# Output projection with the attention results as the stationary operand, normalised and stored by eight groups

## The chip, the cores and the metric

One Trainium2 chip, all 8 cores. Each core computes 2 of the 16 heads of a cross-attention block on its own; nothing is exchanged between cores. The metric is the device time in microseconds of the slowest core. Inputs and outputs are f32.

## The reference

Per head the reference takes 8 of the 64 rows of `x` and 16 of the 128 rows of `h = concat(mem, x)` and reshapes their projections, so that a head of a batch entry becomes a 64 x 64 query and a 128 x 64 key and value block:

```python
q = (x @ w_q).reshape(b, nh, seg_len, d)
k = (h @ w_k).reshape(b, nh, total, d)
v = (h @ w_v).reshape(b, nh, total, d)
r = (R[-total:] @ w_r).reshape(1, nh, total, d)
ac = jnp.einsum('bhid,bhjd->bhij', q + u1, k)
bd = jnp.einsum('bhid,bhjd->bhij', q + u2, r)      # then shifted along j by i
p = jax.nn.softmax(s, axis=-1)                     # s = (ac + bd) / 8, causal
att = (p @ v).reshape(b, seg_len, nh * d)
out = att @ mlp_w
y = out + x
return (y - mu) / jnp.sqrt(var + 1e-05) * ln_gamma + ln_beta
```

b is 128, the model width 128, `mlp_w` is 1024 x 128. A core returns 8 rows of 128 values for each of the 128 batch entries, four rows per head: one row is 16 blocks (a = 0 to 15) of 64 attention values, times `mlp_w`.

## The kernel before

The two heads of a core run one after the other (n = 0, then n = 1, called the last head). A head has 128 batch entries, taken as 64 pairs (entry p and entry 64 + p, called halves z = 0 and 1, on SBUF partitions 0 to 63 and 64 to 127) in 16 groups of 4 pairs. The program of every engine is a loop over slots i; in slot i the engines handle scores, position add, shift and exponentials of group i, row sums and the probabilities' weighting of group i - 2, the transposes of group i - 3 and the values (p @ v, into `att`) of group i - 4. Slots 16 to 21 of a head also start groups 0 to 5 of the next head, so a head's own slots are 6 to 21. Each engine works strictly in the order written.

Beside this run "jobs": products on TensorE into a ring of four PSUM banks, and the copy out of each bank by ScalarE (`ON_ACT`) or VectorE (`ON_DVE`). In the first head's slots these are the second head's projections (`tokens`, `fold`, `pos`, `val`, `key`, `query`). SP's queue issues every DMA, also in slot order: the stores of `pos_out` and `val_out` to DRAM, and two slots ahead of their use the loads `pos_in` (L438) and `val_in` (L447).

The output projection is the jobs `part` and `out`:
- `part_products` (L862, matmuls at L875): `mlp` is stationary (64 x 128, one half z of the partitions), `att` is moving, 8 groups at a time in 128 columns (pair, row). 16 blocks a are summed in PSUM; each half z has its own bank. An f32 matmul is two instructions. In the first head this is done at slots 12 and 20, all 16 blocks at once.
- In the last head the parts are groups 0 to 7, 8 to 11 and 12 to 15 (`LAST_PARTS`). Parts of four groups use 64 moving columns and `mlp` in two column halves. The first part runs in four steps in slots 12 to 15, the second in slots 16 to 19, the third in slot 20 at once, after the values of group 15.
- ScalarE copies each part to `outT` (L578), which has the model index on the partitions.
- `out` at slot 21: four 128x128 transposes of `outT` (L961), then VectorE adds the residual, which SP loaded into `y[n]` in slot 10 (L459): one add of 128x512 (L716), batch entry on the partitions.
- `output_statistics` (L730; bn_stats L735, bn_aggr L740, variance + eps L744), GpSimd's power -0.5 of 128x4 (L542) and `normalise` (scaling by gamma L753, by rstd plus beta L761), each for four rows. For the first head this stands in slot 18 of the last head (`NORM_SLOT`), for the last head behind its loop. The stores are at L480 (first head, one of 256 KB) and L490 (last head, two of 128 KB).

Of the kernel before, what the change touches and what calls it, by code (L numbers as in the profile page):

```python
# [6 lines left out]
def xattn_program(nc, x, h, mask, w_q, w_k, w_v, w_r, mlp_w, u1, u2, R, gamma, beta, out):  # L7
# [14 lines left out]
    GP = 4  # L22
    GROUPS = PAIRS // GP
    PARTS = ((0, 8), (8, 8))
    LAST_PARTS = ((0, 8), (8, 4), (12, 4))
# [19 lines left out]
    OUT_SLOT = GROUPS + LAG_V + 1  # L45
    SUMS_LAG = 2
    NORM_SLOT = GROUPS + SUMS_LAG
# [8 lines left out]
    OUT = [("out", 0)]  # L56

# [32 lines left out]
    def part_jobs(q):  # L90
        return [("part", (q, z)) for z in range(2)]

    def head_slots(last):
# [18 lines left out]
    ON_ACT = ("tokens", "fold", "val", "key", "part")  # L112
    ON_DVE = ("tokens", "fold", "pos", "val_dve", "query", "out")
# [14 lines left out]
    def part_place(n, g):  # L128

        q = next(q for q in PARTS if q[0] <= g < sum(q))  # L130
        return order_of(block_of(n)).index(part_jobs(q)[-1])
# [14 lines left out]
    assert BODY_JOBS % RING == 0  # L146
# [10 lines left out]
    def bank_of(n, at):  # L157
        return ((-PRO_JOBS if n < 0 else 0) + at) % RING
# [19 lines left out]
    with ExitStack() as ctx:  # L178
# [25 lines left out]
        power = sb("power", [128, XR])  # L204
# [26 lines left out]
        outT = sb("outT", [128, XR * MODEL])  # L231
        y = [sb(f"y{n}", [128, XR * MODEL]) for n in range(NH)]
        stats, mean_var = sb("stats", [128, XR, 6]), sb("mean_var", [128, XR, 2])
        rstd = sb("rstd", [128, XR])
# [119 lines left out]
        def att_part(q, z, a):  # L354

            return att[HALF * z:HALF * (z + 1), a, GP * XR * q[0]:GP * XR * sum(q)]
# [13 lines left out]
        def part_cols(q, z):  # L370

            return outT[:, :].rearrange("m (s z p) -> m s z p", s=XR, z=2)[:, :, z, GP * q[0]:GP * sum(q)]

        def part_bank(ps, q):

            return ps[:, 0:GP * XR * q[1]].rearrange("m (p s) -> m p s", s=XR)

        def y_rows(n, first, count):
            return y[n][:, first * MODEL:(first + count) * MODEL].rearrange("b (s m) -> b s m", m=MODEL)
# [8 lines left out]
        def _(sp):  # L388
# [59 lines left out]

            def block_program(n, only=None):
                slots = block_of(n)  # L450
                for i, jobs in numbered_block(n):
# [6 lines left out]
                    if n >= 0 and i == FIRST + 4:  # L458
                        sp.dma_start(y[n][:, :], rows(x_rows, n, XR * MODEL)).then_inc(res_loaded, 16)  # L459
# [17 lines left out]
                    if n > 0 and i == NORM_SLOT + 1:  # L477

                        sp.wait_ge(rows_done, n * XR)
                        sp.dma_start(out[:, (n - 1) * XR:n * XR, :], y_rows(n - 1, 0, XR)).then_inc(out_stored, 16)  # L480
# [5 lines left out]
            for half in range(2):  # L486
                first = half * XR // 2

                sp.wait_ge(rows_done, (NH - 1) * XR + first + XR // 2)
                sp.dma_start(out[:, (NH - 1) * XR + first:(NH - 1) * XR + first + XR // 2, :],  # L490
                             y_rows(NH - 1, first, XR // 2)).then_inc(out_stored, 16)

            sp.wait_ge(out_stored, 16 * (NH + 1))

        @block.gpsimd
        def _(pool):
# [41 lines left out]
            def row_rstd(n):  # L538


                pool.wait_ge(variance_done, n + 1)
                nc.gpsimd.tensor_tensor(rstd[:, :], rstd[:, :], power[:, :], ALU.pow).then_inc(rstd_done, 1)  # L542
# [19 lines left out]
        def _(act):  # L562
            def copy_jobs(n, slots, jobs):

                for at, bank, kind, what in jobs:
# [11 lines left out]
                    if kind == "part":  # L577
                        last = nc.scalar.activation(part_cols(*what), part_bank(ps, what[0]).rearrange("m p s -> m s p"), ACT.Copy)  # L578
# [91 lines left out]
        def _(dve):  # L670
# [9 lines left out]
            def copy_jobs(n, slots, jobs):  # L680

                for at, bank, kind, what in jobs:
# [47 lines left out]
            def output_statistics(n):  # L730


                dve.wait_ge(job_dve, dve_before(n) + count(block_of(n), ON_DVE))
                for s in range(XR):
                    last_stats = nc.vector.bn_stats(stats[:, s, :], y[n][:, s * MODEL:(s + 1) * MODEL])  # L735
                last_stats.then_inc(stats_done, 1)

                dve.wait_ge(stats_done, n + 1)
                for s in range(XR):
                    last_aggr = nc.vector.bn_aggr(mean_var[:, s, :], stats[:, s, :])  # L740
                last_aggr.then_inc(aggr_done, 1)

                dve.wait_ge(aggr_done, n + 1)
# [50 lines left out]
            def block_program(n, only=None):  # L794
# [312 lines left out]
```

## Time and profile before

| | |
|---|---|
| runs | 219.46, 222.65, 234.39 us; median 222.65 |
| profiled execution | 217.71 us |
| its slowest core's span | 215.9 us (the cores: 212.0 to 215.9) |
| mean granted TensorE clock | 0.954 to 0.994 |
| TensorE busy | 192.6 us, 89% of the span |
| weight loads | 159.8 us, 74% |
| VectorE | 143.7 us, 67% |
| ScalarE | 123.7 us, 57% |
| GpSimd | 58.0 us, 27% |
| chain that ended last | TensorE 70%, issue 8%, DMA 7%, ScalarE 5%, VectorE 3% |

The span runs from the first to the last instruction of a core. Busy times overlap between engines; weight loads (PEld) run beside matmuls (PE). A duration of TensorE is that of a pipelined instruction, so the spacing of many in a row is less than one's duration. "x64" in a row of the timeline merges 64 instructions, and its time runs from the first start to the last end. "[1.11 <-...]" is the engine's idle time before the row and what ended it.

### The profile page before, as it was taken

Reading aid. Unit: us, or ns where it says so; the run is one execution under the profiler, and the core shown is the slowest. Engines: PE = TensorE matmul, PEld = TensorE weight load, DVE = VectorE, ACT = ScalarE, POOL = GpSimd, SP = SyncE. Lnnn points to the kernel's source line nnn. Section 1 sums busy time; section 2 is a strip of 40 time slices with the busy share of each in tenths; the row PEclk is TensorE's granted clock in tenths of the full one; section 3 lists DMA queues with packets and bytes.
Section 4 is the critical chain, followed back from the end, with each engine's and each line's share of the span. In section 5 each row is a group of like instructions: output and inputs, shape, how many; then the busy total and the mean of one; then the engine's idle time right before and its main releaser. Section 6 shows DMA issues by size and latency. Waiting matters only on the chain.

```text
span 215.9 us, 6890 instructions; the slowest of 8 cores (212.0 to 215.9 us)
## 1 busy us (share of the span) xinstructions
PE 192.6 (89%) x2720; PEld 159.8 (74%) x2720; DVE 143.7 (67%) x263; ACT 123.7 (57%) x413; POOL 58.0 (27%) x112
## 2 busy tenths in 40 slices
PE   7669999999697999999998999999999867998850
PEld 6558888966586887788867887778888756787740
DVE  1135677973689989848758497557837889963425
ACT  2226832032356879876623367998736589988400
POOL 2004092000002522402222020452221275546201
PEclk9757999999699999999999999999999999999995
DMA  4999099857977848497999465698597479974101
GB/s 119 200 269 172 13 356 345 190 169 201 321 222 200 157 106 196 148 303 214 227 308 274 126 196 142 193 287 250 139 193 119 99 183 217 183 157 101 55 3 49
DMA packets 64876, 39.95 MB, mean 185 GB/s; under 512 B 36284, under 2 KB 55244, under 8 KB 64844
## 3 DMA queue, kind: packets, MB, share of 16 engines
q1 hardware_dynamic: 64844, 39.51, 69.9%
q8 instruction: 22, 0.36, 0.7%
q14 instruction: 10, 0.08, 0.2%
HBM read 22.19 MB, written 17.30 MB: 183 GB/s over the span
## 4 chain that ended last, share of the span: by engine, by line
PE 70%; issue 8%; DMA 7%; ACT 5%; DVE 3%; POOL 2%; SPq 2%; POOLq 1%; DVEq 0%
PE psum L845 15%; PE psum L846 12%; PE psum L847 12%; PE psum L973 7%; PE psum L986 6%; PE psum L998 6%; PE psum L875 6%; ACT prob L614 4%; DMA kT<-in_w_q 4%; PE psum L920 4%; DMA pos_dram<-pos_out 3%; PE psum L913 1%; POOL prob L529 1%; PE psum L1054 1%; ACT probT L595 1%
## 5 line engine op out<-in xcount | busy, mean ns | idle before, releaser
L614 ACT ACTIVATE prob<-prob,shift 128x128 f32<-128x128 f32 x128 | 49.7, 396 | 4.1 <-POOL shift L536 4.1
L726 DVE TENSOR_SCALAR qT<-psum,u1s 128x512 f32<-128x512 f32 x32 | 34.8, 1120 | 10.1 <-PE psum L847 10.0
L586 ACT ACTIVATE kT<-psum 128x512 f32<-128x512 f32 x32 | 19.1, 596 | 28.0 <-PE psum L847 27.3
L529 POOL TENSOR_TENSOR prob<-prob,weight 128x512 f32<-128x512 f32 x32 | 33.3, 1040 | 2.5
L524 POOL TENSOR_TENSOR weight<-inverse,mask_i 128x4 f32<-128x4 f32 x32 | 6.4, 199 | 90.9 <-DVE inverse L792 90.8
L775 DVE TENSOR_TENSOR prob<-psum,pos_in 128x512 f32<-128x512 f32 x32 | 22.0, 687 | 11.5 <-PE psum L973 8.7
L710 DVE TENSOR_TENSOR pos_out<-psum,u2r 128x320 f32<-128x320 f32 (+3 forms) x32 | 18.7, 589 | 14.1 <-PE psum L847 9.8
L583 ACT ACTIVATE val_out<-psum 128x512 f32<-128x512 f32 x24 | 14.3, 596 | 20.2 <-PE psum L847 13.8
L986 PE MATMUL psum<-ident,prob 128*128 128x128 f32 x128 | 20.9, 285 | 4.7 <-ACT probT L595 2.7
L614 ACT ACTIVATION_READ_ACCUMULATOR prob<-prob,shift 128x1 f32 x128 | 25.0, 195 | 0.0
L973 PEld LDWEIGHTS psum<-kT,qT 64*64 64x64 f32 x1024 | 18.2, 137 | 8.3 <-issue 5.4
L973 PE MATMUL psum<-kT,qT 64*64 64x64 f32 x1024 | 22.7, 227 | 0.7 <-DVE prob L775 0.7
L780 DVE SCALAR_TENSOR_TENSOR prob<-prob 128x512 f32<-128x512 f32 x32 | 22.1, 692 | 1.1
L998 PEld LDWEIGHTS psum<-probT,val_in 128*64 128x64 f32 x512 | 17.6, 137 | 6.9 <-issue 4.1
L998 PE MATMUL psum<-probT,val_in 128*64 128x64 f32 x512 | 21.9, 228 | 0.6 <-ACT att L606 0.6
L786 DVE TENSOR_REDUCE least<-prob 128x4 f32<-128x512 f32 x32 | 21.9, 686 | 0.1
L845 PE MATMUL psum<-xT_hi,wq_hi 128*128 128x256 f32 x64 | 18.9, 296 | 2.0 <-issue 2.0
L595 ACT ACTIVATE probT<-psum 128x512 f32<-128x512 f32 x32 | 18.9, 590 | 0.8 <-PE psum L986 0.8
L986 PEld LDWEIGHTS psum<-ident,prob 128*128 128x128 f32 x128 | 13.4, 140 | 7.3 <-POOL prob L529 4.9
L875 PE MATMUL psum<-att,mlp 64*64 64x64 f32 (+1 forms) x448 | 17.6, 246 | 1.3 <-ACT outT L578 0.6
L847 PE MATMUL psum<-xT_hi,wq_lo 128*128 128x256 f32 x64 | 18.4, 287 | 0.0
L846 PE MATMUL psum<-xT_lo,wq_hi 128*128 128x256 f32 x64 | 18.4, 287 | 0.0
(93 smaller groups left out, 348.8 us busy)
## 6 DMA issues: line engine op xcount, KB each, us to landing
pos_dram<-pos_out SPq DMA_DIRECT2D x32, 256.0 KB, 2.4
val_dram<-val_out SPq DMA_DIRECT2D x32, 256.0 KB, 3.9
pos_in<-pos_dram SPq DMA_DIRECT2D x64, 128.0 KB, 3.8
val_in<-val_dram SPq DMA_DIRECT2D x64, 128.0 KB, 3.6
h_tok<-in_h SPq DMA_DIRECT2D x2, 512.0 KB, 7.2
mlp<-in_mlp_w SPq DMA_DIRECT2D x2, 512.0 KB, 14.0
x_tok<-in_x SPq DMA_DIRECT2D x2, 256.0 KB, 3.5
att<-in_w_r SPq DMA_DIRECT2D x1, 512.0 KB, 5.5
```

The lines of the kernel that those rows point to most:

```text
L529: nc.gpsimd.tensor_tensor(p, p, weight[:, g % 4, :].unsqueeze(2).to_broadcast([128, GP, TOT]), ALU.mult).then_inc(prob_done, 1)
L614: last_exp = nc.scalar.activation(e, e, ACT.Exp, bias=shift[:, g % 4, p:p + 1], scale=EXP_SCALE, accum_out=total[:, g % 4, p:p + 1])
L726: last = nc.vector.tensor_scalar(query_cols(g, c), ps.rearrange("k (q s b) -> k q s b", q=2, s=XR), SHRINK, u1s[:, n + 1:n + 2], ALU.mult, ...
L775: nc.vector.tensor_tensor(by_half(s), score_banks.rearrange("k e (r c) -> k e r c", c=NC), by_half(pos_in[g % 4][:, :]), ALU.add).then_inc ...
L780: nc.vector.scalar_tensor_tensor(out=s, in0=s, scalar=0.0, in1=s, op0=ALU.is_equal, op1=ALU.subtract).then_inc(scores_marked, 1)
L845: nc.tensor.matmul(dst, lhs[0], rhs[0], start=True, stop=False)
L846: nc.tensor.matmul(dst, lhs[0], rhs[1], start=False, stop=False)
L847: return nc.tensor.matmul(dst, lhs[1], rhs[0], start=False, stop=True)
L875: last = [nc.tensor.matmul(part_bank(job_bank[bank_of(n, at + z)], q)[m], mlp[HALF * z:HALF * (z + 1), a, m], att_part(q, z, a), start=(a ...
L973: last_mm = nc.tensor.matmul(score_cols(z, e, k), pair_queries(half, e, z, p), pair_keys(half, e, z, p), start=True, stop=True)
L986: last_mm = nc.tensor.transpose(transposed_bank(n, g)[:, 128 * k:128 * (k + 1)], prob[g % 4][:, TOT * k:TOT * (k + 1)], ident[:, :])
L998: last_mm = nc.tensor.matmul(values_bank(n, g)[HALF * z:HALF * (z + 1), SEG * k:SEG * (k + 1)], val_in[g % 4][:, z, k, :], probT[g % 2][:, ...
```

## The change

`part` becomes a product with `att` as the stationary operand: for each block a, half z and set c of four groups, 64 columns of `att` (16 pairs x 4 rows) are loaded and `mlp` streams through in 128 columns. The bank then has (pair, row) on its 128 partitions and the model index on the columns, for eight groups (h = 0 or 1) and one half z. `outT`, its copies and the `out` job with its transposes are gone. VectorE adds the residual from the bank to `y[n][:, h, z, :]`, 128x128. Statistics, power and normalisation are done for two row blocks (z = 0, 1) after each h, in the slot of the part and the one after it; both h of the first head now lie in that head's slots (12 and 13, 20 and 21), those of the last head at 16 and 17, and 20 and 21. In the last head h = 0 is computed in four steps at the ends of slots 12 to 15 with both sets, of h = 1 set 0 in four steps in slots 16 to 19 and set 1 in slot 20. The residual is loaded in slots 8 and 9 by four DMAs of 64 KB a head, and the result stored by four DMAs of 64 KB a head; each moves rows of 512 bytes. The banks of the ring are numbered by a running count, and `bank_free` waits for the exact job four back.

```diff
-    PARTS = ((0, 8), (8, 8))
-    LAST_PARTS = ((0, 8), (8, 4), (12, 4))
+    SET = GROUPS // 4
...
+    def part_slot(h, last):
+
+        return LAG_V + 2 * SET * (h + 1) + (PART_STEPS if last and h == 0 else 0)
...
-        for q in LAST_PARTS if last else PARTS:
-            later = PART_STEPS - 1 if last and sum(q) < GROUPS else 0
-            slots[LAG_V + sum(q) + later][0:0] = part_jobs(q)
-        slots[OUT_SLOT] += OUT
+        for h in range(2):
+            slots[part_slot(h, last)][0:0] = part_jobs(h)
...
-    ON_ACT = ("tokens", "fold", "val", "key", "part")
-    ON_DVE = ("tokens", "fold", "pos", "val_dve", "query", "out")
+    ON_ACT = ("tokens", "fold", "val", "key")
+    ON_DVE = ("tokens", "fold", "pos", "val_dve", "query", "part")
...
+        def att_set(h, c, z, a):
+
+            return att[HALF * z:HALF * (z + 1), a, HALF * (2 * h + c):HALF * (2 * h + c + 1)]
...
+        def model_rows(array, n, h, z):
+
+            b = HALF * z + HP * h
+            return array[b:b + HP, n * XR:(n + 1) * XR, :]
...
+            def store_rows(n, h):
+
+                for z in range(2):
+
+                    sp.wait_ge(rows_done, 2 * (2 * n + h) + z + 1)
+                    sp.dma_start(model_rows(out, n, h, z), y[n][:, h, z, :]).then_inc(out_stored, 16)
...
-                    if n >= 0 and i == FIRST + 4:
-                        sp.dma_start(y[n][:, :], rows(x_rows, n, XR * MODEL)).then_inc(res_loaded, 16)
+                    if n >= 0 and i in (FIRST + 2, FIRST + 3):
+                        h = i - FIRST - 2
+                        for z in range(2):
+                            sp.dma_start(y[n][:, h, z, :], model_rows(x, n, h, z)).then_inc(res_loaded, 16)
...
+                    if n > 0 and i == FIRST + 1:
+                        store_rows(n - 1, 1)
+                    if n >= 0 and i == part_slot(0, slots is LAST) + 2:
+                        store_rows(n, 0)
...
-                    if n > 0 and i == NORM_SLOT:
-                        row_rstd(n - 1)
-                if n == NH - 1:
-                    row_rstd(n)
+                    for h in range(2):
+                        if n >= 0 and i == part_slot(h, slots is LAST):
+                            row_rstd(n, h)
...
-                    if kind == "part":
-                        last = nc.scalar.activation(part_cols(*what), part_bank(ps, what[0]).rearrange("m p s -> m s p"), ACT.Copy)
...
-                        dve.wait_ge(res_loaded, n * 16 + 16)
-                        last = nc.vector.tensor_tensor(y[n][:, :], ps, y[n][:, :], ALU.add)
+                    if kind == "part":
+                        h, z = what
+
+                        dve.wait_ge(res_loaded, n * 64 + 64)
+                        last = nc.vector.tensor_tensor(y[n][:, h, z, :], ps[:, 0:MODEL], y[n][:, h, z, :], ALU.add)
...
-                    if n > 0 and i == NORM_SLOT:
-                        output_statistics(n - 1)
-                        normalise(n - 1)
-                if n == NH - 1:
-                    output_statistics(n)
-                    normalise(n)
+                    for h in range(2):
+                        place = part_slot(h, slots is LAST)
+                        if n >= 0 and i == place:
+                            output_statistics(n, h)
+                        if n >= 0 and i == place + 1:
+                            normalise(n, h)
...
+            def part_products(n, slots, at, h, sets, steps):
+
+                for a in steps:
+                    for c in sets:
+                        last = [nc.tensor.matmul(job_bank[bank_of(n, at + z)][HALF * c:HALF * (c + 1), 0:MODEL], att_set(h, c, z, a),
+                                                 mlp[HALF * z:HALF * (z + 1), a, :], start=(a == 0), stop=(a == NB - 1))
+                                for z in range(2)]
                 return last
...
             def part_step(n, slots, i):
 
-                for q in LAST_PARTS:
-                    step = i - LAG_V - sum(q)
-                    if sum(q) < GROUPS and 0 <= step < PART_STEPS - 1:
-                        part_products(n, slots, order_of(slots).index(part_jobs(q)[0]), q, step)
+                for h, sets, end in (0, (0, 1), 2 * SET), (1, (0,), 3 * SET):
+                    step = i - LAG_V - end
+                    if 0 <= step < PART_STEPS:
+                        if step == 0:
+                            part_ready(n, slots, h, end)
+                        at = order_of(slots).index(part_jobs(h)[0])
+                        last = part_products(n, slots, at, h, sets, range(step * NB // PART_STEPS, (step + 1) * NB // PART_STEPS))
+                        if h == 0 and step == PART_STEPS - 1:
+                            for last_mm in last:
+                                last_mm.then_inc(job_done, 1)
...
-                    if kind == "out":
-                        copied(part_jobs((LAST_PARTS if slots is LAST else PARTS)[-1])[-1])
-                        for s in range(XR):
-                            last = nc.tensor.transpose(ps[:, MODEL * s:MODEL * (s + 1)], outT[:, MODEL * s:MODEL * (s + 1)], ident[:, :])
```

`output_statistics` and `normalise` keep their operations, in loops over the two row blocks instead of four rows; `row_rstd` raises 128x2 values instead of 128x4.

## Rows read from the trace of the kernel before

**Rows 1.** The page, first part: busy time, share, instructions.
```profile
PE 192.6 (89%) x2720; PEld 159.8 (74%) x2720; DVE 143.7 (67%) x263; ACT 123.7 (57%) x413; POOL 58.0 (27%) x112
```

**Rows 2.** Busy time by stretch: length, engines (instructions), clock, DMA share, GB/s.
```profile
140.00:150.00 10.00, 10.00 (x149) 7.64 (x148) 6.65 (x12) 9.21 (x32) 4.19 (x9) 1.00 0.90 267
...
180.00:185.00 5.00, 4.15 (x120) 3.47 (x120) 4.61 (x9) 5.00 (x23) 3.21 (x7) 1.00 1.01 205
...
190.00:195.00 5.00, 5.00 (x103) 4.22 (x100) 4.01 (x8) 4.08 (x18) 2.01 (x5) 1.00 0.70 148
```

**Rows 3.** Timeline, TensorE's projection matmuls: start us, us, engine, line.
```profile
116.04 3.84 PE L875 MATMUL psum<-att,mlp 64*128 64x128 f32 x64
...
190.28 1.16 PE L875 MATMUL psum<-att,mlp 64*128 64x128 f32 x16
...
197.85 0.69 PE L875 MATMUL psum<-att,mlp 64*64 64x64 f32 x32
...
204.94 1.38 PE L875 MATMUL psum<-att,mlp 64*64 64x64 f32 x76 [0.57 <-ACT outT L578]
...
206.90 1.03 PE L875 MATMUL psum<-att,mlp 64*64 64x64 f32 x52 [0.57 <-issue]
```

**Rows 4.** Timeline of the end, all engines.
```profile
207.96 0.34 ACT L578 ACTIVATE outT<-psum 128x64 f32<-128x64 f32 x2 [3.05 <-PE psum L875]
...
208.55 0.63 PE L961 MATMUL psum<-ident,outT 128*128 128x128 f32 x4 [0.62 <-ACT outT L578]
209.22 0.69 DVE L716 TENSOR_TENSOR y<-psum,y 128x512 f32<-128x512 f32 x1 [6.66 <-PE psum L961]
209.94 0.87 DVE L735 BATCH_NORM_STATS2 stats<-y 128x6 f32<-128x128 f32 x4
210.85 0.38 DVE L740 BATCH_NORM_AGGREGATE mean_var<-stats 128x2 f32<-128x6 f32 x4
211.26 0.17 DVE L744 TENSOR_SCALAR rstd<-mean_var 128x4 f32<-128x4 f32 x1
...
211.51 1.05 POOL L542 TENSOR_TENSOR rstd<-rstd,power 128x4 f32<-128x4 f32 x1 [10.13 <-DVE rstd L744]
212.60 1.14 DVE L761 SCALAR_TENSOR_TENSOR y<-y,rstd,beta_b 128x128 f32<-128x128 f32 x4
213.24 0.86 SPq L490 DMA_DIRECT2D out<-y  x2
```

**Rows 5.** Between the heads: VectorE's timeline; then a wait (in total, times, longest).
```profile
169.03 1.12 DVE L726 TENSOR_SCALAR qT<-psum,u1s 128x512 f32<-128x512 f32 x1 [0.75 <-PE psum L847]
169.99 0.69 DVE L716 TENSOR_TENSOR y<-psum,y 128x512 f32<-128x512 f32 x1
170.59 0.69 DVE L775 TENSOR_TENSOR prob<-psum,pos_in 128x512 f32<-128x512 f32 x1
...
ACT prob L614 <- POOL shift L536: 1.1, 1, 1.1
```

**Rows 6.** Groups by line and form, 100 to 216 us: busy, mean ns, idle before.
```profile
L536 POOL TENSOR_TENSOR shift<-least,minus_scale 128x4 f32<-128x4 f32 x22 | 4.8, 220 | 0.0
...
L710 DVE TENSOR_TENSOR pos_out<-psum,u2r 128x448 f32<-128x448 f32 x3 | 1.9, 621 | 0.8 <-PE psum L847 0.8
...
L710 DVE TENSOR_TENSOR pos_out<-psum,u2r 128x320 f32<-128x320 f32 x3 | 1.5, 488 | 3.1 <-PE psum L847 3.1
```

**Rows 7.** DMA: timeline rows; queue totals (packets, MB, share) of 100:104 and 170:216 us.
```profile
102.51 0.78 SPq L459 DMA_DIRECT2D y<-in_x  x1
...
113.95 0.47 PE L845 MATMUL psum<-hT_hi,wk_hi 128*128 128x512 f32 x1 [1.11 <-DVE pos_out L710]
...
202.59 0.35 SPq L480 DMA_DIRECT2D out<-y  x1
...
q1 hardware_dynamic: 1437, 1.25, 97.9%
...
q1 hardware_dynamic: 14490, 5.01, 49.0%
```

More of the change, by code:

```diff
@@ L88, in prologue_slots, with part_jobs @@
         return slots
-    def part_jobs(q):
-        return [("part", (q, z)) for z in range(2)]
+    def part_jobs(h):
+        return [("part", (h, z)) for z in range(2)]
+    def part_slot(h, last):
+        return LAG_V + 2 * SET * (h + 1) + (PART_STEPS if last and h == 0 else 0)
     def head_slots(last):
@@ L128, in part_place @@
     def part_place(n, g):
-        q = next(q for q in PARTS if q[0] <= g < sum(q))
-        return order_of(block_of(n)).index(part_jobs(q)[-1])
+        return order_of(block_of(n)).index(part_jobs(g // (2 * SET))[-1])
     def portion(jobs, k, portions):
@@ L157, in bank_of @@
     def bank_of(n, at):
[L158 removed]
+        return (jobs_before(n) + at) % RING
     def numbered_block(n):
@@ L230, in xattn_program @@
         att = sb("att", [128, NB, PAIRS * XR])
[L231 to L234, printed above, removed]
+        y = [sb(f"y{n}", [128, 2, 2, MODEL]) for n in range(NH)]
+        stats, mean_var = sb("stats", [128, 2 * NH, 2, 6]), sb("mean_var", [128, 2 * NH, 2, 2])
+        rstd = sb("rstd", [128, 2 * NH, 2])
         psum = ctx.enter_context(nc.psum_tensor("psum", [128, 8, BANK], F32))
@@ L485, in _ @@
             block_program(NH - 1)
[L486 to L493, printed above, removed]
+            store_rows(NH - 1, 1)
+            sp.wait_ge(out_stored, 16 * 4 * NH)
         @block.gpsimd
@@ L746, in normalise @@
[L746 to L749 removed]
+                dve.wait_ge(aggr_done, k + 1)
+                nc.vector.tensor_scalar(rstd[:, k, :], mean_var[:, k, :, 1], EPS, None, ALU.add).then_inc(variance_done, 1)
+            def normalise(n, h):
+                k = 2 * n + h
+                dve.wait_ge(aggr_done, k + 1)
                 dve.wait_ge(beta_loaded, 32)
[L751 to L753 removed]
+                for z in range(2):
+                    row = y[n][:, h, z, :]
+                    nc.vector.scalar_tensor_tensor(out=row, in0=row, scalar=mean_var[:, k, z, 0:1], in1=gamma_b[:, :],
@@ L862, in part_products @@
-            def part_products(n, slots, at, q, step=None):
-                if not step:
-                    bank_free(n, slots, at)
-                    bank_free(n, slots, at + 1)
-                    pe.wait_ge(mlp_loaded, 32)
-                    pe.wait_ge(att_done, n * GROUPS + sum(q))
-                steps, columns = NB // PART_STEPS, HALF if q[1] == GP else 128
-                for a in range(NB) if step is None else range(step * steps, (step + 1) * steps):
-                    for first in range(0, 128, columns):
-                        m = slice(first, first + columns)
-                        last = [nc.tensor.matmul(part_bank(job_bank[bank_of(n, at + z)], q)[m], mlp[HALF * z:HALF * (z + 1), a, m],
-                                                 att_part(q, z, a), start=(a == 0), stop=(a == NB - 1)) for z in range(2)]
-                return last
@@ L890, in do_jobs @@
                     if kind == "part":
-                        q, z = what
-                        if z == 0:
-                            step = PART_STEPS - 1 if slots is LAST and sum(q) < GROUPS else None
-                            for last in part_products(n, slots, at, q, step):
-                                last.then_inc(job_done, 1)
+                        h, z = what
+                        if z == 0 and (slots is not LAST or h == 1):
+                            part_ready(n, slots, h, 2 * SET * (h + 1))
+                            for last_mm in part_products(n, slots, at, h, (1,) if slots is LAST else (0, 1), range(NB)):
+                                last_mm.then_inc(job_done, 1)
                         continue
```

75 lines of the change are left out of this document (30 added, 45 removed).

## The prediction

> **What bounds the kernel now.** I read the page's first part first: TensorE is busy 89% of the span [rows 1]. That is an average over stages, so I went to the busy time by stretch [rows 2]. From 140 to 150 us (first head's groups, with the second head's projections beside them) TensorE is busy all 10.00 us; ScalarE has 9.21 and VectorE 6.65. From 180 to 185 us only the second head's attention is left: ScalarE is busy 5.00 of 5 us and TensorE 4.15, so ScalarE sets the pace. From 190 to 195 us TensorE is full again (5.00), because the output projection of groups 0 to 7 is spread over four slots there. Then I read the timeline of the end [rows 4]: once TensorE has finished the last projection, copy, transposes, add, statistics, power, scaling and store follow one another with nothing beside them. So a microsecond of TensorE counts in the first head and in the last slots, a microsecond of ScalarE between, and every engine counts after the last matmul. The other place where nothing is hidden is the change from one head to the next [rows 5].
>
> **The sum** is made against the profiled execution: 217.71 us, span 215.9.
>
> *The tail, -2.9.* Now it runs from the end of the last projection matmul (207.93) to the span's end: 215.9 - 207.93 = 7.97 us [rows 3, 4]. After the change:
> - Gone: two copies to outT (207.96) and four transposes; the add starts at 209.22 instead of 207.96.
> - Add: two of 128x128 instead of one of 128x512 (0.69). No row has that shape. From 128x448 to 128x320 the same kind of operation falls from 621 to 488 ns, 1.04 ns a column, so 128 columns give 488 - 200 = 0.29 us [rows 6]. Two back to back: 0.20 + 0.29 = 0.49.
> - Statistics: four bn_stats took 0.87 from the first start, two take half of that plus the fill, 0.50. Four bn_aggr took 0.38, two 0.25. The small add 0.17, hand-over to GpSimd 0.08.
> - Power: 1.05 us for 128x4. A multiply of 128x4 on GpSimd takes 0.22 [rows 6]. If what lies above that goes by column, 128x2 takes 0.22 + 0.83/2 = 0.63. Bounds 0.22 and 1.05; I take 0.63, between two rows of which the 1.05 is the same operation and half the work. The first scaling (two of 0.34) hides behind it.
> - Last scaling: first row block 0.35, second 0.27 later. First store issues at once, the second 0.35 after it.
> - From the start of the last store's issue (213.24 + 0.51) to the end of the span lie 2.13 us; I keep it.
> Sum: 0.03 + 0.49 + 0.03 + 0.50 + 0.03 + 0.25 + 0.03 + 0.17 + 0.08 + 0.63 + 0.04 + 0.35 + 0.35 + 2.13 = 5.11. So 7.97 - 5.11 = -2.9 (-2.4 if the power stays at 1.05, -3.3 if it costs 0.22).
>
> *The last projection, +0.85.* Now 128 instructions (each f32 matmul is two), all four 64x64 tiles of the array in turn, 64 moving columns. 204.94 to 207.93 is 2.99 us, of which 0.57 is a stop for issue; 76 of them take 1.38 us and 32 take 0.69 [rows 3], so they come every 0.69/44 = 15.7 ns. After: set 1 only, 32 matmuls, 64 instructions with 128 moving columns, and only the two row halves can overlap. That is exactly the spacing of the body's part now: 64 instructions in 3.84 us, with (3.84 - 1.16)/48 = 56 ns between two. So 3.84 - 2.99 = +0.85. A short instruction holds its tile for 4 x 15.7 = 63 ns with 64 columns, this one for 2 x 56 = 112 ns with 128: columns rule, and the narrower weights can hardly give back more than 0.15. Bounds: +0.7, and +1.4 if the stop for issue comes again.
>
> *Slots 12 to 20 of the last head, -0.2.* Four steps now take 16 instructions of 64x128, 1.16 us [rows 3]; they become 32 instructions on four tiles. With four tiles instead of two at work and the same columns each, the spacing halves to 28 ns: 0.9 to 1.15 us a step, 0 to -0.4 in all (that pattern on four tiles is in the rows with 64 columns only). Four steps of set 0 of groups 8 to 15 replace four of 32 short instructions (0.69): 16 instructions, 1.16, +0.4 each with what overlaps. These lie in slots 16 to 19, where ScalarE's work no longer includes copies of parts; the last step for groups 0 to 7 moves behind slot 15's values, which come a step (1.1 us) sooner for ScalarE; and step 3 of set 0 lies beside the last copy to att. Net about nothing; bounds -0.5 and +0.8.
>
> *The body's two parts, 0.* 64 instructions 56 ns apart become 128 at 28. Bounds -0.3 and 0 each, unless the column halves don't overlap (a rival below). Here a rule of the Trainium skill speaks against the change: "TensorE: Matmul & The Clock Gate", in its part on packing small matmuls, says that a weight load overlaps a running matmul only if the row group differs. By it, two column tiles over one row half would queue, and the parts would cost what the rival below gives. The trace does not agree for 64 columns: 32 such instructions take 0.69 us [rows 3].
>
> *VectorE between the heads, +0.6.* Statistics of groups 8 to 15 of the first head (0.9 us) now stand at the end of slot 20, the normalisation (four scalings, 1.2 us) at the end of slot 21; the 128x512 add (0.60 from start to start) leaves slot 21. The two new adds come while VectorE has nothing but TensorE's next product to wait for. VectorE now waits 0.75 us before the query copy at 169.03 [rows 5]; that absorbs most of the statistics. The rest, 0.15 + 1.2 - 0.60 = 0.75, delays the scores of group 6 that now follow at 170.59, then GpSimd's shift and ScalarE's exponentials, which wait 1.1 us for that shift [rows 5]. ScalarE is full from there on, so nobody takes it back. I take +0.6; bounds 0 and 1.5 (nothing absorbed).
>
> *VectorE at slots 12 and 13 of the first head, 0.* Adds 0.5, statistics 0.9, power 0.6 on GpSimd, scalings 1.2. Queued behind them on VectorE are the scores of groups 13 and 14, for which GpSimd and then ScalarE wait. Cover: VectorE is idle a third of the time there, and probabilities are transposed three slots after their scores. It is thin, as ScalarE is 92% busy just after [rows 2]. Without the cover it costs up to 1.2.
>
> *The residual's load, -0.4.* One load of 256 KB (2 KB packets), issued at 102.51 for the first head, becomes four of 64 KB (512-byte packets) in slots 8 and 9, before that. From 100 to 104 us the DMA engines are 97.9% busy, and TensorE then stands 1.11 us for a copy that waited for such a store [rows 7]. 256 KB at that stretch's 1.25 MB in 4 us is 0.8 us. I take half: the issues (0.35 us each as for the store at 202.59, or up to the 0.78 at 102.51 [rows 7]) now push SP's queue by about 1.3 us ahead of that point, partly into SP's own waits. Bounds -0.9 and +0.9. Packets of 512 bytes: 1437 packets of 870 bytes took 0.979 x 4 x 16 / 1437 = 43.6 ns, 14490 of 346 bytes 24.9 ns, so about 31 ns for 512 bytes and 86 for 2 KB [rows 7]. A residual then costs 512 x 31 / 16 = 1.0 us of all engines instead of 0.7, nothing on this path. The Trainium skill ("DMA: Bandwidth & Descriptors", Specifications) puts line rate at 512 bytes and more, by which even that difference would vanish. The stores of the first head, 0.35 us to issue [rows 7], go from 202.59 to slots 14 and 7; loads there are issued two slots ahead.
>
> Total: -2.9 + 0.85 - 0.2 + 0 + 0.6 + 0 - 0.4 = -2.05 us, so 217.7 becomes 215.7 (-0.9%). The runs shown are 219.46, 222.65 and 234.39; their median is 4.9 above the profiled execution and the highest lies 5% above the middle one. I put the sum on the mean of the two lower, 221.06: **219.0 us**. Two per cent, about what a measurement can tell from no change here, is 4.4 us.
>
> **Rivals.**
> 1. *The new work in the body isn't covered* (0.22). VectorE's statistics and scalings, and SP's six extra DMAs a head, sit in queues ahead of scores and loads. For: ScalarE at 92%, DMA at 98% [rows 2, 7]. Against: VectorE's third of idle time. Price: +1.2 at slots 12 and 13, +0.9 more between the heads, +1.3 for SP: -2.05 + 3.4 = +1.4, 222.4 us. It passes no change once 2.05 of the 3.4 are real.
> 2. *The column halves don't overlap with 128 moving columns*: slower (0.07). Each instruction then costs 56 ns: 128 x 28 = +3.6 us in each of two body parts, +0.9 in each of four steps: +10.8 - 2.05 = +8.7, 229.8 us. It decides on the spacing: 384 instructions lie there, so above 28 + 2.05/0.384 = 33 ns the change is slower than before. Against: the four-tile rows [rows 3].
> 3. *All bounds fall well*: power 0.22, last projection +0.7, slots 12 to 20 -0.5, between the heads 0, residual -0.9: -3.3 + 0.7 - 0.5 - 0.9 = -4.0, 217.1 us (0.12). It stands near the 2% line (216.6), and what goes beyond its terms passes it.
> 4. *The tail's gain is eaten* by a stop for issue in the last projection and a power of 1.05 (0.08): -2.4 + 1.4 - 0.2 + 0.6 - 0.4 = -1.0, 220.1 us.
> My forecast has the remaining 0.51.
>
> **How the numbers follow.** Forecast and rivals 1 and 4 lie within 2% (0.81 together, less 0.03 for worse mixtures, with 0.02 of rival 3); of rival 3 most, 0.10, is counted as faster, as its terms are few and an unseen one decides it; slower is rival 2 with 0.03 of mixtures: 0.10. Within 2%: 0.80. The range leaves out rival 2 and the mixtures above it, and takes in rival 3 and rival 1 with 1.5 us beyond each: 215.5 to 224.
>
> **What would show it.** Right: in the last projection 64 instructions spaced 56 ns and no transposes; about 5.1 us from its last matmul to the end; power near 0.63 us; body parts of 3.8 us with 128 instructions; first-head normalisation around 133 and 170 us, and the first scores of the last head some 0.6 us later after it; less DMA wait at 105 to 113 us. Wrong: body parts of 7 us; gaps in TensorE after slot 13; scores waiting for pos_in in the last head; a power that doesn't shrink.

## The result and the profile after

Over 20 runs each, the changed kernel has a median of 222.25 us against 220.63; the ratio of the undisturbed executions is 1.0133, with a 95% interval of 1.0093 to 1.0174 (disturbed executions are left out of ratios, which is why it isn't the quotient of the medians). The change made the kernel slower by 1.3%, about 2.9 us, where 0.9% faster was forecast. In ratios below, 0.01 is 2.2 us.

The page of the changed kernel, span and busy times, beside [rows 1]:

```profile
span 219.7 us, 7020 instructions; the slowest of 8 cores (211.7 to 219.7 us)
...
PE 195.5 (89%) x2776; PEld 161.7 (74%) x2776; DVE 145.6 (66%) x271; ACT 122.4 (56%) x403; POOL 59.3 (27%) x114
```

Up to the end of the last projection TensorE is busy 3.5 us more than before (195.5 against 192.6 less 0.6 for the transposes behind it) and stands 2.5 us more: the loss is not waiting alone. The starts of the same work in both timelines tell where it came in (slowest core of each):

| place | before | after | late so far |
|---|---|---|---|
| first head, part at slot 12 | 116.04 | 116.16 | +0.1 |
| first head, part at slot 20 | 156.37 | 158.59 | +2.2 |
| last head, position add of group 6 | 170.59 | 173.11 | +2.5 |
| last head, first projection step, slot 12 | 187.37 | 191.37 | +4.0 |
| last head, transposes of slot 16 | 196.59 | 202.34 | +5.8 |
| last projection matmul ends | 207.93 | 213.98 | +6.1 |
| end of the span | 215.9 | 219.7 | +3.8 |

The tail gains 2.3 us, near the forecast; everything ahead of it loses 6.

These are two cores, one of each kernel, and they are not typical: in the same two executions the middle of the eight spans is 214.2 us before and 214.4 after. On the core shown TensorE also has stops "for issue" of 2.2 us from 114 us on (0.49 before 122.03, 0.43 before 150.24, 0.22 before 190.76, 1.10 before 195.99), on the other cores 0 to 1.6, and 0.6 on the core shown of the kernel before. No run here takes them apart, so the table says where this core was late, not what each place costs.

**Slots 13 to 15 of the first head.** The timeline before, where group 12's transposes are fed:

```profile
132.77 0.69 DVE L775 TENSOR_TENSOR prob<-psum,pos_in 128x512 f32<-128x512 f32 x1
...
134.63 1.04 POOL L529 TENSOR_TENSOR prob<-prob,weight 128x512 f32<-128x512 f32 x1
...
135.73 0.66 PE L986 MATMUL psum<-ident,prob 128*128 128x128 f32 x4
```

and after:

```profile
133.48 0.60 DVE L747 SCALAR_TENSOR_TENSOR y<-y,mean_var,gamma_b 128x128 f32<-128x128 f32 x2
133.98 0.62 DVE L755 SCALAR_TENSOR_TENSOR y<-y,rstd,beta_b 128x128 f32<-128x128 f32 x2
134.51 0.69 DVE L769 TENSOR_TENSOR prob<-psum,pos_in 128x512 f32<-128x512 f32 x1
...
136.37 1.04 POOL L521 TENSOR_TENSOR prob<-prob,weight 128x512 f32<-128x512 f32 x1
...
137.46 0.66 PE L982 MATMUL psum<-ident,prob 128*128 128x128 f32 x4 [0.95 <-POOL prob L521]
```

Before, GpSimd's weighting ended at 135.67 and TensorE began the transposes at 135.73: no slack to speak of. The reciprocal of group 12 that GpSimd needs stands inside VectorE's work for group 14. After, the scalings push that work, GpSimd follows, and TensorE, the full engine, stands 0.95 us. It does so on all eight cores of the changed kernel (0.94 to 0.95) and on none of the kernel before. Of the 2.1 us that the table loses between slots 12 and 20 this is 0.95; two of the stops for issue are another 0.9.

**Between the heads.** TensorE before, then VectorE and TensorE after, then the busy times by stretch after (columns as in [rows 2]):

```profile
171.33 0.69 PE L973 MATMUL psum<-kT,qT 64*64 64x64 f32 x32 [0.68 <-DVE prob L775]
...
173.54 0.66 PE L986 MATMUL psum<-ident,prob 128*128 128x128 f32 x4 [0.90 <-POOL prob L529]
```

```profile
172.08 0.58 DVE L747 SCALAR_TENSOR_TENSOR y<-y,mean_var,gamma_b 128x128 f32<-128x128 f32 x2
172.59 0.60 DVE L755 SCALAR_TENSOR_TENSOR y<-y,rstd,beta_b 128x128 f32<-128x128 f32 x2
173.11 0.68 DVE L769 TENSOR_TENSOR prob<-psum,pos_in 128x512 f32<-128x512 f32 x1
...
173.84 0.69 PE L969 MATMUL psum<-kT,qT 64*64 64x64 f32 x32 [1.55 <-DVE prob L769]
...
176.05 1.11 PE L982 MATMUL psum<-ident,prob 128*128 128x128 f32 x4 [0.90 <-POOL prob L521]
177.09 1.13 PE L969 MATMUL psum<-kT,qT 64*64 64x64 f32 x32
```

```profile
175.00:180.00 5.00, 4.10 (x70) 3.23 (x70) 3.91 (x9) 3.19 (x14) 3.13 (x6) 0.66 0.57 127
```

TensorE stands 1.55 us for the scores from VectorE, where it stood 0.68 before, and 0.90 us for GpSimd's weighting, as before. Both values are the same on all eight cores. Then, on the core shown, it works with a granted clock of 0.66 over five microseconds: part of it at 1.2 GHz instead of 2.4, so four transposes take 1.11 instead of 0.66 us and 32 score matmuls 1.13 instead of 0.69. ScalarE, which should be full from here, is busy 3.19 of 5 us.

**Loads in the last head.** SP's queue (issues only) before, with the one residual load, then after, then the chain that ended last after:

```profile
176.93 0.51 SPq L459 DMA_DIRECT2D y<-in_x  x1
```

```profile
172.95 1.50 SPq L442 DMA_DIRECT2D out<-y  x2
174.50 1.25 SPq L456 DMA_DIRECT2D y<-in_x  x2
175.80 1.27 SPq L426 DMA_DIRECT2D pos_in<-pos_dram  x2
177.12 1.16 SPq L435 DMA_DIRECT2D val_in<-val_dram  x2
178.32 2.30 SPq L456 DMA_DIRECT2D y<-in_x  x2
```

```profile
183.88 5.15 DMA pos_in<-pos_dram
...
189.10 0.70 DVE prob L769
```

The two stores and the four residual loads fill 5.05 us of SP's queue between 173 and 181 us; the load for the position add at 189.10 is issued at 183.88 and lands as the last thing that this add waits for. From 165 us on VectorE waits for `pos_in` on all eight cores, 0.2 to 4.3 us in all; in the kernel before only on one, 0.2 us.

**The end.** The last projection, and what follows it, beside [rows 3, 4]:

```profile
209.62 4.36 PE L858 MATMUL psum<-mlp,att 64*64 64x128 f32 x80
...
213.97 0.49 DVE L707 TENSOR_TENSOR y<-psum,y 128x128 f32<-128x128 f32 x2 [7.75 <-PE psum L858]
214.50 0.49 DVE L728 BATCH_NORM_STATS2 stats<-y 128x6 f32<-128x128 f32 x2
215.02 0.25 DVE L733 BATCH_NORM_AGGREGATE mean_var<-stats 128x2 f32<-128x6 f32 x2
215.30 0.17 DVE L737 TENSOR_SCALAR rstd<-mean_var 128x2 f32<-128x2 f32 x1
...
215.55 0.73 POOL L535 TENSOR_TENSOR rstd<-rstd,power 128x2 f32<-128x2 f32 x1 [9.47 <-DVE rstd L737]
216.31 0.61 DVE L755 SCALAR_TENSOR_TENSOR y<-y,rstd,beta_b 128x128 f32<-128x128 f32 x2 [0.32 <-POOL rstd L535]
216.69 1.19 SPq L442 DMA_DIRECT2D out<-y  x2
```

From the last matmul (213.98) to the end of the span lie 5.7 us instead of 8.0.

### The profile page after: what moved, and what is told of

Its sections match the earlier page's. It is cut to its first block, busy times and chain, and to the rows that moved or that the text cites. A ratio compares the mean times of both kernels' runs of the same rounds, so it can differ in the third digit from the quotient of the medians.

```text
span 219.7 us, 7020 instructions; the slowest of 8 cores (211.7 to 219.7 us)
## 1 busy us (share of the span) xinstructions
PE 195.5 (89%) x2776; PEld 161.7 (74%) x2776; DVE 145.6 (66%) x271; ACT 122.4 (56%) x403; POOL 59.3 (27%) x114
## 4 chain that ended last, share of the span: by engine, by line
PE 68%; DMA 9%; issue 9%; DVE 7%; POOL 3%; SPq 2%; POOLq 0%; DVEq 0%
PE psum L839 14%; PE psum L840 12%; PE psum L841 12%; PE psum L969 6%; PE psum L994 6%; PE psum L982 6%; PE psum L858 6%; DMA kT<-in_w_q 4%; PE psum L920 4%; DMA pos_dram<-pos_out 3%; DMA pos_in<-pos_dram 2%; POOL prob L521 2%; DVE prob L769 2%; PE psum L913 1%; DVE prob L774 1%
## 5 line engine op out<-in xcount | busy, mean ns | idle before, releaser
L982 PE MATMUL psum<-ident,prob 128*128 128x128 f32 x128 | 21.4, 291 | 4.9 <-POOL prob L521 2.9
L994 PEld LDWEIGHTS psum<-probT,val_in 128*64 128x64 f32 x512 | 18.1, 140 | 7.7 <-issue 6.1
L994 PE MATMUL psum<-probT,val_in 128*64 128x64 f32 x512 | 22.6, 231 | 1.1 <-issue 1.1
L858 PE MATMUL psum<-mlp,att 64*64 64x128 f32 x512 | 20.3, 273 | 1.1 <-issue 1.1
L858 PEld LDWEIGHTS psum<-mlp,att 64*64 64x64 f32 x512 | 17.4, 133 | 2.5 <-issue 2.0
```

Source lines behind the costliest of these rows:

```text
L858: last = [nc.tensor.matmul(job_bank[bank_of(n, at + z)][HALF * c:HALF * (c + 1), 0:MODEL], att_set(h, c, z, a), mlp[HALF * z:HALF * (z + 1 ...
L982: last_mm = nc.tensor.transpose(transposed_bank(n, g)[:, 128 * k:128 * (k + 1)], prob[g % 4][:, TOT * k:TOT * (k + 1)], ident[:, :])
L994: last_mm = nc.tensor.matmul(values_bank(n, g)[HALF * z:HALF * (z + 1), SEG * k:SEG * (k + 1)], val_in[g % 4][:, z, k, :], probT[g % 2][:, ...
```

## The experiments

Three theories. A: VectorE's and GpSimd's work in front of scores, in the first head and between the heads. B: SP's queue and the DMAs, late loads in the last head. C: TensorE's projection of groups 8 to 15 in the last head, whose set 0 is done ahead of time on half of the array. Each run is compared with the kernel before; the changed kernel stands at 1.0133.

### Normalisation in slot 18 of the last head

```diff
-                    for h in range(2):
-                        place = part_slot(h, slots is LAST)
-                        if n >= 0 and i == place:
-                            output_statistics(n, h)
-                        if n >= 0 and i == place + 1:
-                            normalise(n, h)
+                    if slots is LAST and i == NORM_SLOT:
+                        for k in range(3):
+                            output_statistics(k // 2, k % 2)
+                        for k in range(3):
+                            normalise(k // 2, k % 2)
+                    if slots is LAST and i == part_slot(1, True):
+                        output_statistics(n, 1)
+                    if slots is LAST and i == part_slot(1, True) + 1:
+                        normalise(n, 1)
```

> The changed kernel, but statistics, power, scalings and stores of its first three blocks (both of the first head, the first of the last head) all stand in slot 18 of the last head, where VectorE has nothing else to do, as in the kernel before. The projection itself is unchanged. Theory A (the time was lost to VectorE's and GpSimd's new work in front of scores, at slots 12 and 13, 20 and 21 of the first head): about 2.5 to 3 us less than the changed kernel, so level with the kernel before (ratio 1.000 rather than 1.013), and no stretch of half clock after the first head. Theory B (the time was lost to SP's queue and the DMA engines, late pos_in loads in the last head): at most 1 us less, as only three of four stores move away, 1.009. Theory C (the time was lost in TensorE's projection of groups 8 to 15 of the last head): no gain, 1.013.

Measured: ratio 0.9892 (0.9804 to 0.9981), 2.4% below the changed kernel, more than A expected. The transposes of slot 15 no longer wait, on any core, and TensorE's wait for the scores between the heads is 0.51 us instead of 1.55. The stretch after the first head runs at full clock; ScalarE is full in it:

```profile
136.40 0.66 PE L987 MATMUL psum<-ident,prob 128*128 128x128 f32 x4
```

```profile
175.00:180.00 5.00, 3.59 (x107) 2.90 (x103) 4.06 (x9) 5.00 (x23) 2.68 (x7) 1.00 0.81 173
```

So the new projection is a gain where its normalisation stays out of the way. The surplus over A's 3 us may be part of B's, which isn't shown: though the residual's loads stand where they stood, VectorE waits for `pos_in` in the last head on four cores only (0.7 to 4.1 us; on the slowest, none).

### The first block alone at slots 12 and 13

The edit of the copy for VectorE, against the run with normalisation in slot 18:

```diff
+                    if slots is BODY and i == part_slot(0, False):
+                        output_statistics(n, 0)
+                    if slots is BODY and i == part_slot(0, False) + 1:
+                        normalise(n, 0)
...
-                        for k in range(3):
+                        for k in range(1, 3):
```

> As the run with normalisation in slot 18, but the first block of the first head keeps its statistics, power and scalings at slots 12 and 13 (its stores stay late). Tells the two places of theory A apart: if slots 12 and 13 cost 1.3 us as in the trace, the ratio is 0.995 against 0.989; if they cost nothing, it stays at 0.989 and everything lies between the heads.

Measured: 1.0031 (0.9979 to 1.0082) against 0.9892. One block of two 128x128 tiles at slots 12 and 13 costs 1.4%, some 3 us, more than the 1.3 us expected from the trace. The intervals only touch, so the size is rough, but the place is shown: TensorE's wait of 0.94 to 0.96 us at slot 15 is back on all eight cores. Not all of the 1.4% need be that wait: VectorE also waits for `pos_in` in the last head again, on seven cores, 1.1 to 5.9 us. What is left to 1.0133, 1.0%, goes with the block between the heads, the one at slots 16 and 17 of the last head, and the stores of all three.

### The kernel before with VectorE's extra work

```diff
+                    if slots is BODY and i in (12, 20):
+                        extra_statistics(i == 20)
+                    if slots is BODY and i in (13, 21):
+                        extra_scalings(i == 21)
```

The extra operations are two bn_stats, two bn_aggr and an add, or four scalings, on `gamma_b`; their results are unused.

> The kernel before with extra work on VectorE only: in the first head, two bn_stats, two bn_aggr and a small add at the end of slots 12 and 20 (0.9 us each), and four scalings of 128x128 at the end of slots 13 and 21 (1.1 us each), on other data, nobody reads the results. No power on GpSimd, no DMA. Theory A says this alone is the larger part of the loss: 1 to 1.5 us at slots 12 to 15, where transposes of group 12 wait for GpSimd, and 1.5 to 2 between the heads (0.6 more than in the changed kernel, since the 128x512 add stays): 2.5 to 3.5 us slower, ratio about 1.013. If VectorE's idle third covered it, as the prediction had it for slots 12 and 13, 1.000 to 1.005.

Measured: 1.0208 (1.0084 to 1.0332), more than expected. About 4 us of VectorE's time in the kernel before make it some 4.6 us slower, by the interval 1.8 to 7.3, so at most about half of it is covered. Its trace has the same picture as the changed kernel at slot 15:

```profile
136.66 1.10 DVE L782 SCALAR_TENSOR_TENSOR y<-gamma_b,e_mean,beta_b 128x128 f32<-128x128 f32 x4
137.69 0.68 DVE L796 TENSOR_TENSOR prob<-psum,pos_in 128x512 f32<-128x512 f32 x1
```

```profile
140.63 0.66 PE L1011 MATMUL psum<-ident,prob 128*128 128x128 f32 x4 [0.94 <-POOL prob L532]
```

This wait, too, is there on all eight cores (0.94 to 0.95), and the one between the heads is 1.72 us. Theory A is shown from both sides: taken out of the changed kernel the loss goes, put into the old one it comes. The added work has no power on GpSimd, so VectorE's part is enough for it.

### Late loads and stores

```diff
-                    if n >= 0 and i in (FIRST + 2, FIRST + 3):
-                        h = i - FIRST - 2
+                    if n >= 0 and i in RES_SLOTS[slots is LAST]:
+                        h = RES_SLOTS[slots is LAST].index(i)
...
+    RES_SLOTS = ((FIRST + 4, GROUPS + 2), (LOAD_SLOT, LOAD_SLOT + 1))
...
-                    if n > 0 and i == FIRST + 1:
+                    if n > 0 and i == LOAD_SLOT:
                         store_rows(n - 1, 1)
```

> The changed kernel, but the residual is loaded in slots 10 and 18 of the first head and slots 14 and 15 of the last head (two loads of 64 KB each), and the stores of the first head's second half stand in slot 14 of the last head, behind nearly all loads of pos_in. Theory B: VectorE no longer waits for pos_in in the last head and the end comes 1 to 1.5 us sooner than in the changed kernel, ratio about 1.007. Theory A: the wait goes but what is behind it is full anyway, 1.012 to 1.014. Theory C: 1.013.

Here, and wherever below the last head's loads are late, `res_loaded` is one semaphore for each h instead of one for both. Measured: 1.0008 (0.9963 to 1.0053), 1.25% below the changed kernel: B has a share. Three further runs split it.

### The stores alone, late

```diff
-                    if n > 0 and i == FIRST + 1:
-                        store_rows(n - 1, 1)
-                    if n >= 0 and i == part_slot(0, slots is LAST) + 2:
-                        store_rows(n, 0)
+                    if slots is LAST and i == GROUPS + SUMS_LAG + 1:
+                        for k in range(3):
+                            store_rows(k // 2, k % 2)
```

> The changed kernel, only the stores of its first three blocks move to slot 19 of the last head. It tells whether the gain of the run with normalisation in slot 18 came from these stores, which moved with it. Theory A: no, 1.010 to 1.013. Theory B: the stores in slot 7 of the last head hold SP up until VectorE has normalised, so about 0.7 to 1 us less, 1.009.

Measured: 1.0125 (1.0030 to 1.0221): the stores cost nothing that can be seen, though the interval leaves room for 1.0%; the gain of 2.4% of the run with normalisation in slot 18 can't have come from them alone. In this trace VectorE waits for `pos_in` in the last head on only two cores (1.1 and 1.4 us), and yet no gain can be seen.

### The last head's residual loads alone, late

The loop over the slots is that of the run with late loads and stores; only the slots differ:

```diff
+    RES_SLOTS = ((FIRST + 2, FIRST + 3), (LOAD_SLOT, LOAD_SLOT + 1))
```

> The changed kernel, only the last head's residual loads move from slots 8 and 9 to 14 and 15. The run with late loads and stores was 1.2% better than the changed kernel, and the stores alone gave nothing. Theory B in the last head (VectorE waited 1.5 us for pos_in at 189 us): the whole gain is here, ratio 1.000 to 1.005. If it lay in the first head's loads, 1.010 to 1.013.

Measured: 1.0018 (0.9962 to 1.0075): as near as the intervals tell, the whole of B is in the last head's loads in slots 8 and 9. VectorE's wait for `pos_in` in the last head shrinks from 0.2 to 4.3 us on all eight cores to 0.4 us on one.

### The kernel before with the residual loaded early

```diff
-                    if n >= 0 and i == FIRST + 4:
-                        sp.dma_start(y[n][:, :], rows(x_rows, n, XR * MODEL)).then_inc(res_loaded, 16)
+                    if n >= 0 and i in (FIRST + 2, FIRST + 3):
+                        for s in range(2 * (i - FIRST - 2), 2 * (i - FIRST - 2) + 2):
+                            sp.dma_start(y[n][:, s * MODEL:(s + 1) * MODEL], x[:, n * XR + s, :]).then_inc(res_loaded, 16)
```

> The kernel before, but the residual is loaded by four DMAs of 64 KB with rows of 512 bytes in slots 8 and 9, as in the changed kernel, instead of one of 256 KB in slot 10. Nothing else differs. Theory B: they push SP's queue in the last head, pos_in comes late, 0.5 to 1.5 us slower (1.002 to 1.007). The prediction's step (the load leaves the full DMA stretch at 100 us): 0.4 us faster, 0.998.

Measured: 1.0007 (0.9943 to 1.0071). Neither B's loss nor the forecast's gain shows, and VectorE waits for `pos_in` on no core in the last head. The same loads in the same slots are harmless in the kernel before and cost 1.15% in the changed one. What in the changed kernel makes them late isn't shown; A's delay is one candidate, and the last two runs below speak against its being needed.

### The last projection at once

```diff
-                for h, sets, end in (0, (0, 1), 2 * SET), (1, (0,), 3 * SET):
+                for h, sets, end in ((0, (0, 1), 2 * SET),):
...
-                            for last_mm in part_products(n, slots, at, h, (1,) if slots is LAST else (0, 1), range(NB)):
+                            for last_mm in part_products(n, slots, at, h, (0, 1), range(NB)):
```

> The changed kernel, but groups 8 to 15 of the last head are projected at once in slot 20, both sets, as in the first head; the four steps of set 0 in slots 16 to 19 are gone. Theory C (with one set only two of the four tiles work, 56 ns apart, so set 0 ahead of time saves nothing): 128 instructions in slot 20 take the same 3.65 us as 64 do now, and four steps of 1.0 us leave slots 16 to 19, where TensorE is full: 3 to 4 us less than the changed kernel, ratio about 0.997. Rival (the work in slot 20 doubles with its instructions, to 7.3 us): no gain, 1.013 or more. Theories A and B: no part of the loss lies here.

Measured: 0.9956 (0.9874 to 1.0037), 1.8% below the changed kernel. 128 instructions on four tiles take about what 64 took on two:

```profile
202.59 0.79 POOL L535 TENSOR_TENSOR rstd<-rstd,power 128x2 f32<-128x2 f32 x1 [1.63 <-DVE rstd L737]
...
203.61 1.04 POOL L521 TENSOR_TENSOR prob<-prob,weight 128x512 f32<-128x512 f32 x1
...
204.71 0.66 PE L982 MATMUL psum<-ident,prob 128*128 128x128 f32 x4 [1.26 <-POOL prob L521]
...
207.31 3.72 PE L858 MATMUL psum<-mlp,att 64*64 64x128 f32 x128 [0.57 <-ACT att L596]
```

With the steps gone TensorE waits 1.26 us for the last weighting, which stands on GpSimd behind the power of slot 16: A again.

### The kernel before with an unsplit last projection

```diff
-    LAST_PARTS = ((0, 8), (8, 4), (12, 4))
+    LAST_PARTS = ((0, 8), (8, 8))
```

> The kernel before, but groups 8 to 15 of the last head are projected as one part in slot 20, mlp stationary in 128 columns, 64 instructions, instead of four groups in four steps and four groups in slot 20. Slot 20 takes 3.8 us instead of 3.0, four steps of 0.6 to 0.7 us leave slots 16 to 19, where TensorE also waits for ScalarE. Theory C's counting (a step ahead of time is worth only what it takes out of slot 20): 2.6 us out, 0.8 in, of the 2.6 about 1 hidden in waits, so 0.5 to 1.8 us faster, 0.992 to 0.998. If steps ahead are free, 0.8 us slower, 1.004.

Measured: 0.9975 (0.9922 to 1.0029). The direction is C's, but no change is within the interval; this stays undecided. In the kernel before, steps ahead of time used all four tiles and took work out of slot 20; in the changed one they take none out.

### Without B's edit, and all three

The first has the edits of normalisation in slot 18 and of the last projection at once. The second has the residual's late loads too and differs in nothing else: the stores are late in both.

> Normalisation and stores of the first three blocks in slot 18 and the last projection at once in slot 20; the residual loaded in slots 8 and 9 as in the changed kernel. If the late loads (theory B) have a cost of their own, this stays about 1 us above the run with all three edits (ratio 0.975 to 0.98 against 0.971). If the loads hurt only while VectorE and SP were late for other reasons, it is level with it, 0.971.

> The three edits together: normalisation in slot 18, late loads and stores, last projection at once. If the three costs are separate, 2.5 to 3 (A), 0 to 1.5 (B) and 3 to 4 (C) add up: 6 to 8 us less than the changed kernel, ratio about 0.98 to the kernel before. If one cause covers another, the ratio stays at about 0.99.

Measured: 0.9798 (0.9699 to 0.9897) and 0.9708 (0.9614 to 0.9803). The three gains of 2.4, 1.25 and 1.8% would make 0.959; they make 0.971, so they overlap. By the measured values the overlap lies mainly between A and C: these two alone would make 0.9715 and make 0.9798, and the late loads then take off another 0.9 of their 1.25%. The traces agree: without late loads VectorE still waits for `pos_in` in the last head on four cores, 2.1 to 3.8 us, though A's work is gone; with them on none. So B doesn't seem to need A's delay, but the two intervals overlap, and it isn't proven. Both beat both kernels: with its median of 214.99 us against 220.21, the version with all three edits is 2.9% faster than the kernel before and 4.2% faster than the change as made.

## Why the prediction was wrong, by its steps

- **VectorE at slots 12 and 13, 0: failed.** I took VectorE's idle third and "three slots after their scores" as cover and named up to 1.2 as the price without it. The right reading is a chain, not a share: VectorE's reciprocal of group 12, GpSimd's weighting, TensorE's transposes had 0.06 us of slack. TensorE stands 0.95 us there on every core; the runs give about 1.4% (0.9892 to 1.0031), in part perhaps through late loads in the last head. At 3 us it is alone enough to turn the forecast's -2.05.
- **VectorE between the heads, +0.6: right in kind, but not the whole price.** The scores' add went from +2.2 to +2.5 late, 0.3 us, and TensorE's wait for scores grew by 0.87. What the prediction had no term for is that on some cores the granted clock fell to its lower level after these waits; with that and the late loads the last head's first slots lost 1.5 us more on the core shown. That term, the block in slots 16 and 17 and the stores together: 1.0%.
- **The residual's load, -0.4: wrong in sign.** In the kernel before it did nothing, in either head (1.0007). In the last head of the changed kernel, which I had only named for its packets, it cost 1.15%. One issue was costed at 0.35 to 0.78 us; two together took 1.25 and 2.30. What packets of 512 bytes cost against 2 KB no run here takes apart.
- **Last projection, +0.85: measured about +0.5.** 80 instructions on two tiles (the last step and slot 20) took 4.36 us and the 16 of a step 1.09, so they come (4.36 - 1.09)/64 = 51 ns apart, not 56; 64 of them make about 3.5 us against 2.99. What I passed over is that doing set 0 ahead saves nothing in slot 20; left out, the kernel gains 1.8%.
- **Slots 12 to 20 of the last head, -0.2.** On the core shown slots 12 to 16 took 1.8 us more than before: 1.10 are a stop for issue in slot 13, which no row announced, and the rest stays open (two steps took 1.10 us instead of 1.16, the stop split one, and the last took 1.56). Slots 16 to 20 came out 0.2 us shorter. How much of this is the kernel and how much this execution no run tells.
- **The body's parts, 0: right.** 128 instructions took 3.72 us where 64 took 3.84 [rows 3]; the spacing is (3.72 - 1.10)/96 = 27 ns against the 28 forecast. With an instruction every 27 ns on four tiles and every 51 on two, the column halves do run beside each other over the same rows. By the rule of the Trainium skill that the prediction quotes ("TensorE: Matmul & The Clock Gate", packing small matmuls) they would queue; for this pattern the trace doesn't agree, and that rival is refuted.
- **The tail, -2.9: measured -2.3.** Copies and transposes went as forecast, adds and statistics to 0.01 us. The power took 0.73 us, not 0.63, and the last stores' issue 1.19 us for two, not 0.70.

Rival 1 came true. Its places were right (slots 12 and 13, between the heads, SP in the last head); at +1.4 against a measured +2.9 it was too cheap by half. That its 222.4 us lies next to the measured median of 222.25 is luck: it was added to 221.06, and the kernel before has a median of 220.63 over its 20 runs.

## What to carry to other kernels

Before work is put on an engine that "is idle a third of the time", follow what its next instruction feeds until the full engine is reached, and take the slack of that chain from two rows: when the feeder ended and when the full engine began. Work that ends in a store can wait for the one place where its engine feeds nobody; here moving it to slot 18 turned 1.3% slower into 1.1% faster. And doing part of a product ahead of time helps only if what remains is cheaper on the array: 64 instructions on two tiles cost about as much as 128 on four.

## What the runs showed that I had not expected

The granted clock between the heads. The page's clock row for single cores of the profiled executions (40 slices, tenths), in this order: changed kernel core 7, the kernel before with VectorE's extra work core 7, normalisation in slot 18 core 5:

```profile
PEclk9999999999999999999999999999999958999997
```

```profile
PEclk9758999999999999999996999999999958999995
```

```profile
PEclk9999999999979999999999999999999999999997
```

A dip to 5, 6 or 7 tenths in the slices just after the first head's end appears on some cores and not on others. What TensorE did before it is nearly the same on all eight cores of a kernel: it stood for the scores from VectorE, worked for about 1.3 us, and stood 0.90 us for GpSimd's weighting (less on three cores with VectorE's extra work). Only the first wait differs from kernel to kernel, and the dips go with it:

| wait for the scores | kernels | cores with a dip |
|---|---|---|
| 0.51 us | normalisation in slot 18; the first block alone at slots 12 and 13; without B's edit; all three | 0 of 32 |
| 0.68 us | the kernel before; the same with the residual early; the same with an unsplit last projection | 1 of 24 |
| 1.55 us | the changed kernel; late loads and stores; stores alone late; last projection at once; last head's loads late | 4, 4, 4, 5 and 0 of 8 each |
| 1.72 us | the kernel before with VectorE's extra work | 7 of 8 |

So a wait there can cost twice: itself, and about three microseconds of work at 1.2 GHz. It doesn't always: with the same 1.55 us on all its cores, the kernel with only the last head's loads late has no dip at all, so what else decides stays open. This is from one profiled execution of each kernel; how often it falls in other executions was not measured.
